# One bank table for the whole attention, halved last sums, and added negated means in a fused attention and feed-forward kernel

**Profile.** One profiled execution on the slowest core, in us unless ns is written; L12 is line 12 of the kernel. 1 busy time (PEld: TensorE's weight loads), 2 busy tenths in 40 slices (PEclk: granted clock), 3 DMA queues, 4 the chain that ended last, 5 costly groups with the idle time before them and its releaser, 6 DMA issues.

```text
span 339.6 us, 6606 instructions
## 1 busy us (share of the span) xinstructions
PE 316.8 (93%) x2208; PEld 280.6 (83%) x2208; DVE 246.9 (73%) x708; ACT 236.0 (69%) x543; POOL 230.4 (68%) x316
## 2 busy tenths in 40 slices
PE   3789798799999999999989999999999999999894
PEld 3577386688999898999988889999999989998783
DVE  3587799689897676998856688776746657875475
ACT  3589886676676697986767786846839998862250
POOL 4979654966588895795987856878677268773101
PEclk9799999999999999999999999999999999999998
DMA  7991052004034000011000001020000000000011
GB/s 193 391 377 61 0 147 72 0 2 142 0 101 118 0 18 2 0 32 33 3 1 0 2 2 32 2 48 2 0 2 0 3 1 3 0 2 0 2 62 62
DMA packets 17456, 16.28 MB, mean 48 GB/s; under 512 B 9104, under 2 KB 14864, under 8 KB 17424
## 3 DMA queue, kind: packets, MB, share of 16 engines
q1 hardware_dynamic: 16864, 15.61, 14.9%
q10 hardware_dynamic: 560, 0.26, 0.3%
HBM read 12.85 MB, written 1.05 MB: 41 GB/s over the span
## 4 chain that ended last, share of the span: by engine, by line
PE 57%; POOL 19%; ACT 9%; issue 7%; DVE 6%; DMA 1%; POOLq 0%; DVEq 0%; ACTq 0%
PE pb L1804 37%; POOL xn L442 6%; PE pb L2030 6%; PE pb L2082 5%; POOL sm L516 3%; POOL rstd L436 3%; PE pb L2125 2%; ACT sm L811 2%; PE pb L1879 2%; POOL xb L481 2%; POOL step L522 1%; DMA xa<-in_x 1%; ACT oT_hi L824 1%; PE pb L1971 1%; ACT pT_hi L818 1%
## 5 line engine op out<-in xcount | busy, mean ns | idle before, releaser
L516 POOL TENSOR_SCALAR sm<-sm,srec,mask_all 128x256 f32<-128x256 f32 x128 | 70.1, 561 | 44.7 <-DVE srec L1352 44.6
L811 ACT ACTIVATE sm<-sm,smin 128x256 f32<-128x256 f32 x128 | 63.8, 502 | 10.3 <-DVE smin L1346 9.5
L1346 DVE CUSTOM_DVE_ANT_0 sm<-pb,mask_all 128x256 f32<-128x256 f32 x128 | 48.3, 418 | 5.8 <-PE pb L1804 5.5
L1356 DVE TENSOR_TENSOR pT_lo<-pb,pT_hi 128x512 fp32r<-128x512 f32 x64 | 43.2, 684 | 6.6 <-ACT pT_hi L818 6.2
L818 ACT ACTIVATE pT_hi<-pb 128x512 fp32r<-128x512 f32 x64 | 37.0, 592 | 11.4 <-PE pb L2030 11.1
L1804 PE MATMUL pb<-ctx_hi,q_hi 128*128 128x256 f32 x128 | 38.5, 301 | 0.1
L1804 PE MATMUL pb<-n_hi,oT_hi 128*128 128x256 f32 x128 | 38.5, 301 | 0.0
L1804 PE MATMUL pb<-xT_hi,m_hi 128*128 128x256 f32 x128 | 37.8, 296 | 0.1
L1804 PE MATMUL pb<-xT_lo,m_hi 128*128 128x256 f32 x128 | 36.1, 282 | 0.0
L1804 PE MATMUL pb<-xT_hi,m_lo 128*128 128x256 f32 x128 | 36.1, 282 | 0.0
L2030 PE MATMUL pb<-identf,sm 128*128 128x128 f32 x256 | 35.5, 274 | 0.6 <-POOL sm L516 0.6
(11 more groups left out here) (188 smaller groups left out, 956.4 us busy)
## 6 DMA issues: line engine op xcount, KB each, us to landing
w_raw<-in_w SPq DMA_DIRECT2D x4, 576.0 KB, 4.5
wraw<-in_wgvT SPq DMA_DIRECT2D x4, 512.0 KB, 8.7
wraw<-in_woutT SPq DMA_DIRECT2D x2, 512.0 KB, 10.2
out<-xb SPq DMA_DIRECT2D x4, 256.0 KB, 2.2
xa<-in_x SPq DMA_DIRECT2D x3, 256.0 KB, 7.3
xb<-in_ctxT SPq DMA_DIRECT2D x2, 256.0 KB, 5.4
stage<-in_wk SPq DMA_DIRECT2D x1, 512.0 KB, 11.0
wqo_first<-in_wq SPq DMA_DIRECT2D x1, 512.0 KB, 9.0
```

Of the source, the lines that this page charges most:

```text
L516: g.tensor_scalar(sm[:, n % 2, k, :], sm[:, n % 2, k, :], srec[:, n % 2, k:k + 1], mask_all[:, b, S:S + 1], ALU.mult, ALU.mult).then_inc(n ...
L811: a.activation(sm[:, n % 2, k, :], sm[:, n % 2, k, :], ACT.Exp, bias=smin[:, n % 2, k:k + 1], scale=-1.0, accum_out=ssum[:, n % 2, k:k + 1 ...
L1346: v.tensor_tensor_reduce(out=sm[:, n % 2, k, :], in0=bank(1 + k // 2)[:, (k % 2) * S:(k % 2 + 1) * S], in1=mask_all[:, b, 0:S], scale=1.0, ...
L1356: v.tensor_tensor(pT_lo[:, c, :], bank(3 + c), as_f32(pT_hi[:, c, :]), ALU.subtract).then_inc(pT_lo_done, 1)
```

**Timings so far.**

- median of 3 runs: 341.55 us (341.51 to 342.88)
- profiled execution: time, span: 341.42 us, 339.6 us
- PE (TensorE matmul) busy: 316.8 us, 93%
- DVE (VectorE) busy: 246.9 us, 73%
- ACT (ScalarE) busy: 236.0 us, 69%
- POOL (GpSimd) busy: 230.4 us, 68%
- mean granted TensorE clock: 0.991
- chain that ended last: PE, POOL, ACT, issue, DVE: 57%, 19%, 9%, 7%, 6%
- of that chain: normalised rows on POOL (L442): 6%

**Task.**

```python
x = x + _L0_xattn_ref(_layernorm(x), ctx_1024, Wq, bq, Wk, bk)
x = x + _L0_ffn_ref(_layernorm(x), w_norm, w_gv, w_out)      # 8-bit activations, ternary weights
x = x + _L1_xattn_ref(_layernorm(x), ctx_1024, mask, Wq, Wk, Wv, Wo)
x = x + _L1_ffn_ref(_layernorm(x), gate_w, up_w, down_w, gate_scale, up_scale, down_scale)

def _layernorm(x, axis=-1, eps=1e-05):
    m = jnp.mean(x, axis=axis, keepdims=True)
    v = jnp.var(x, axis=axis, keepdims=True)
    return (x - m) / jnp.sqrt(v + eps)

# _L1_xattn_ref
q = (text_hidden @ Wq).reshape(B, T_text, N_HEADS, HEAD_DIM).transpose(0, 2, 1, 3)
scores = jnp.einsum('bhtd,bhsd->bhts', q, k) / scale
attn = jax.nn.softmax(jnp.where(mask, scores, -jnp.inf), axis=-1)
out = jnp.einsum('bhts,bhsd->bhtd', attn, v)      # then @ Wo

# _L1_ffn_ref
gate = jax.nn.silu(_quantized_matmul(x, gate_w, gate_scale))
up = _quantized_matmul(x, up_w, up_scale)
return _quantized_matmul(gate * up, down_w, down_scale)
```

**Change tried.**

- PASSING gets entries for the attention too: queries ("q"), scores ("s"), turned probabilities ("pT") and context sums ("ctx"), and for the second half of the last gate and up products. All of them take their bank from the table, over banks 0 to 5 and 7; the output sums keep bank 6. The waits on fixed banks are dropped for the wait in `passing`.
- The down sums of the last feed-forward are made in two halves of two row tiles each, each half with a bank and a semaphore of its own (down_ps, down2_ps).
- DVE writes the negated mean nmean beside the mean; GpSimd adds it where it subtracted the mean, and adds hadd where it subtracted it.
- The order of the functions on every engine's program, and of the loads, is another one. The amount of work is the same otherwise.

The diff, cut to its core:

```diff
-        y_added = sem("y_added")
+        y_added, down2_ps = sem("y_added"), sem("down2_ps")
...
-        PASSING = [("context", 0, 7), ("project", 0, 5), ("project", 1, 4), ("xn", 0, 7), ("xn", 1, 5), ("energy", 0, 3),
-                   ("project", 2, 2), ("energy", 1, 7), ("context", 1, 0), ("energy", 2, 6), ("probs", 0, 4), ("mean", 0, 5),
...
+        PASSING = [("context", 0, 3), ("project", 0, 0), ("xn", 0, 5), ("energy", 0, 6), ("project", 1, 3), ("project", 2, 7),
...
+                   ("rows", 0, 5), ("vo", 5, 1), ("value", 5, 3), ("q", 0, 4), ("qk", 5, 6), ("qk", 6, 2), ("s", 0, 5),
+                   ("s", 1, 4), ("q", 1, 7), ("q", 2, 5), ("s", 2, 4), ("s", 3, 6), ("vo", 6, 0), ("value", 6, 4), ("qk", 7, 7),
+                   ("vo", 7, 3), ("pT", 0, 1), ("pT", 1, 0), ("s", 4, 5), ("s", 5, 6), ("q", 3, 1), ("q", 4, 0),
+                   ("value", 7, 2), ("ctx", 0, 6), ("pT", 2, 5), ("pT", 3, 4), ("s", 6, 3), ("s", 7, 1), ("ctx", 1, 4),
...
-                    "rows4": (x4T_lo_done, n + 1), "gate4": (g4_done, n + 1), "up4": (fuse_done, n + 1)}[what]
+                    "q": (q_lo_done, n + 1), "s": (sm_done, 2 * (n + 1)), "pT": (pT_lo_done, n + 1), "ctx": (oT_lo_done, n + 1),
+                    "rows4": (x4T_lo_done, n + 1), "gate4": (g4_done, n + 1) if n < KI else (silu4_done, n + 1), "up4": (fuse_done, n + 1)}[what]
...
-                    g.tensor_scalar(dst[:, t, :], src[:, tt, :], mv[:, tt, 0:1], rstd[:, 0, tt:tt + 1],
-                                    ALU.subtract, ALU.mult).then_inc(done, 1)
+                    g.tensor_scalar(dst[:, t, :], src[:, tt, :], nmean[:, tt:tt + 1], rstd[:, 0, tt:tt + 1],
+                                    ALU.add, ALU.mult).then_inc(done, 1)
...
-                g.tensor_tensor(hadd[:, tiles(b)], rstd[:, 0, tiles(b)], mv[:, tiles(b), 0], ALU.mult).then_inc(base_step, 1)
+                g.tensor_tensor(hadd[:, tiles(b)], rstd[:, 0, tiles(b)], nmean[:, tiles(b)], ALU.mult).then_inc(base_step, 1)
...
-                    g.tensor_scalar(xb[:, t, :], xa[:, t, :], hfac[:, t:t + 1], hadd[:, t:t + 1], ALU.mult, ALU.subtract).then_inc(base_done, 1)
+                    g.tensor_scalar(xb[:, t, :], xa[:, t, :], hfac[:, t:t + 1], hadd[:, t:t + 1], ALU.mult, ALU.add).then_inc(base_done, 1)
...
-                a.activation(fuse[:, c - KI, :], bank(c % 2), ACT.Silu, scale=gsc4[:, c - KI:c - KI + 1]).then_inc(silu4_done, 1)
+                act.wait_ge(down2_ps, c - KI + 1)
+                a.activation(fuse[:, c - KI, :], bank(passing_bank("gate4", c)), ACT.Silu, scale=gsc4[:, c - KI:c - KI + 1]).then_inc(silu4_done, 1)
...
+                v.tensor_scalar(nmean[:, sl], mv[:, sl, 0], -1.0, None, ALU.mult)
...
-                    v.tensor_tensor_reduce(out=sm[:, n % 2, k, :], in0=bank(1 + k // 2)[:, (k % 2) * S:(k % 2 + 1) * S],
+                    v.tensor_tensor_reduce(out=sm[:, n % 2, k, :], in0=bank(passing_bank("s", 2 * n + h))[:, (k % 2) * S:(k % 2 + 1) * S],
...
-                dve.wait_ge(down_ps, KI * (h + 1) if n == 0 or h == 0 else KI * (h + 1) + 1)
+                dve.wait_ge((down_ps, down2_ps)[n], KI * (h + 1))
...
             def queries(n):
                 b, i = divmod(n, PAIRS)
-                if n >= 1:
-                    pe.wait_ge(q_lo_done, n)
                 if i == 0:
                     pe.wait_ge(xT_lo_done, b + 1)
                 if b == 0:
                     pe.wait_ge(m_lo_done, i + 1)
-                if n == 0:
-                    left, count = left_bank(last_passing(0))
-                    pe.wait_ge(left, count)
+                at = passing("q", n)
                 tok = slice(b * TOK, (b + 1) * TOK)
                 for h in range(2):
                     head = slice(h * P, (h + 1) * P)
-                    last = product(bank(0)[:, h * TOK:(h + 1) * TOK],
+                    last = product(bank(at)[:, h * TOK:(h + 1) * TOK],
                                    [(m_hi[:, i, k, head], m_lo[:, i, k, head], xT_hi[:, k, tok], xT_lo[:, k, tok]) for k in range(KD)])
                 last.then_inc(q_ps, 1)
 
@@ -2002,44 +2030,29 @@
                 b = n // PAIRS
                 keys = slice(b * S, (b + 1) * S)
                 pe.wait_ge(q_lo_done, n + 1)
-                if n == 0 and h == 0:
-                    left, count = left_bank(last_passing(1))
-                    pe.wait_ge(left, count)
-                if n == 0 and h == 1:
-                    left, count = left_bank(last_passing(2))
-                    pe.wait_ge(left, count)
-                if n >= 1:
-                    pe.wait_ge(sm_done, 4 * (n - 1) + 2 * h + 2)
+                if h == 0 and n % (2 * PAIRS) == 0:
+                    pe.wait_ge(ctx_lo_done, b // 2 + 1)
+                at = passing("s", 2 * n + h)
                 for t in range(TB):
                     rows = slice(h * TOK + t * P, h * TOK + (t + 1) * P)
-                    last = product(bank(1 + h)[:, t * S:(t + 1) * S],
+                    last = product(bank(at)[:, t * S:(t + 1) * S],
                                    [(q_hi[:, rows], q_lo[:, rows], ctx_hi[:, keys], ctx_lo[:, keys])])
                 last.then_inc(s_ps, 1)
 
             def probs4(n, c):
                 pe.wait_ge(norm_done, 4 * (n + 1))
-                if n == 0 and c == 0:
-                    left, count = left_bank(last_passing(3))
-                    pe.wait_ge(left, count)
-                if n == 0 and c == 1:
-                    left, count = left_bank(last_passing(4))
-                    pe.wait_ge(left, count)
-                if n >= 1:
-                    pe.wait_ge(pT_lo_done, SC * (n - 1) + c + 1)
+                at = passing("pT", SC * n + c)
                 for k in range(4):
-                    last = t_.transpose(bank(3 + c)[:, k * P:(k + 1) * P], sm[:, n % 2, k, c * P:(c + 1) * P], identf[:])
+                    last = t_.transpose(bank(at)[:, k * P:(k + 1) * P], sm[:, n % 2, k, c * P:(c + 1) * P], identf[:])
                 last.then_inc(pT_ps, 1)
 
             def contexts(n, c):
                 b = n // PAIRS
                 if n == 0 and c == 0:
                     pe.wait_ge(cr_lo_done, 2)
-                    left, count = left_bank(last_passing(5))
-                    pe.wait_ge(left, count)
-                if n >= 1 and c == 0:
-                    pe.wait_ge(oT_lo_done, n)
                 pe.wait_ge(pT_lo_done, SC * n + c + 1)
-                last = product(bank(5), [(cr_hi[:, b * SC + c, :], cr_lo[:, b * SC + c, :], pT_hi[:, c, :], pT_lo[:, c, :])],
+                at = passing("ctx", n) if c == 0 else passing_bank("ctx", n)
+                last = product(bank(at), [(cr_hi[:, b * SC + c, :], cr_lo[:, b * SC + c, :], pT_hi[:, c, :], pT_lo[:, c, :])],
                                start=c == 0, stop=c == SC - 1)
                 if c == SC - 1:
                     last.then_inc(oT_ps, 1)
@@ -2087,475 +2100,476 @@
                 pe.wait_ge(x4T_lo_done, 2 * (c // KI + 1))
                 if c == 0:
                     pe.wait_ge(w8_done, GATE_UP_PIECES)
-                if c < KI:
-                    at = passing("gate4", c)
-                else:
-                    at = c % 2
-                    if c < KI + 2:
-                        pe.wait_ge(q_lo_done, STEPS)
-                        pe.wait_ge(sm_done, 4 * STEPS)
-                    else:
-                        pe.wait_ge(silu4_done, c - 1)
+                at = passing("gate4", c)
                 wide4(gate8, c, bank(at)).then_inc(g4_ps, 1)
 
             def up4(c):
-                if c < KI:
-                    at = passing("up4", c)
-                else:
-                    at = (2, 7)[c % 2]
-                    if c == KI:
-                        pe.wait_ge(sm_done, 4 * STEPS)
-                    if c == KI + 1:
-                        left, count = left_bank(last_passing(7))
-                        pe.wait_ge(left, count)
-                    if c >= KI + 2:
-                        pe.wait_ge(fuse_done, c - 1)
+                at = passing("up4", c)
                 wide4(up8, c, bank(at)).then_inc(u4_ps, 1)
 
-            def down(c):
+
+            def down(c, n):
                 h, i = divmod(c, KI)
                 pe.wait_ge(f_lo_done, c + 1)
-                if c == 0:
+                if c == 0 and n == 0:
                     pe.wait_ge(w8_done, B * EIGHTS)
-                    pe.wait_ge(pT_lo_done, SC * STEPS)
-                if c == KI:
+                    left, count = left_bank(last_passing(3))
+                    pe.wait_ge(left, count)
+                if c == 0 and n == 1:
+                    left, count = left_bank(last_passing(4))
+                    pe.wait_ge(left, count)
+                if c == KI and n == 0:
+                    left, count = left_bank(last_passing(5))
+                    pe.wait_ge(left, count)
+                if c == KI and n == 1:
                     pe.wait_ge(x3_done, B)
-                for t in range(TH):
```

(278 more changed lines are left out.)

892 lines of the change are left out of this document (435 added, 457 removed), and 32 rows, old and new, of the table PASSING.

**Estimate beforehand.** The prediction took the tensor engine to bound the attention, with idle time at the ends; 341.55 - 3.5 (cheaper GpSimd tiles) - 0.65 (halved last sums) - 1.5 (banks and order at the end) = 335.9 us, range 330.5 to 340.3 us.

**Effect.** The edit saved 2.9% of the run time.

The kernel after takes 331.77 us (331.62 to 332.5), the one before 341.53 us in the same comparison: a ratio of 0.971, 95% interval 0.968 to 0.974, or 9.76 us less. The prediction was 335.9 us, in a range of 330.5 to 340.3 us.

The account below looks back on a forecast made before the run.

Parts of the forecast that it names:

- The price of the tile: GpSimd normalised row tiles: add-and-multiply taken at multiply-multiply's 561 ns instead of 1231 ns, saving about 0.67 us per tile.
- The gain from it: TensorE's waits for normalised row tiles, 7.4 us: cheaper tiles shrink them by at most 6.5 us, counted as 3.5 us.
- The discount: Opening waits for row tiles: some of the at most 6.5 us turns into waits for arriving input and weights, leaving 3.5 us.
- the ceiling: The part of GpSimd's saving the end feels is bounded by TensorE's waits for these tiles, 7.4 us.
- The banks and the order at the end: Last gate and up products take any free bank; with new order around last rows, 1.5 of 4.91 us idle.
- The prediction's first statement: Attention, 120 to 160 us: TensorE busy 39.94 of 40 us, so new banks have nothing to fill there.
- The halved last sums: Kernel's end: first half scaled while the second is summed, taking one evacuation of about 0.65 us off.
- The way to the other side: Attention: rotating banks delay scores and turned probabilities, 0.1 us in 64 half steps; 6.4 us back, near 342.5 us; slower 0.09.
- the largest term: Cheaper GpSimd tiles shorten TensorE's waits for normalised rows: 3.5 us off the time.

**Why the prediction was right, and where its steps missed.**

**The main cause.** Nearly the whole gain is one operation on GpSimd: a tile of normalised rows made by add-and-multiply with the negated mean instead of subtract-and-multiply with the mean. With that edit alone, in the old order and with the old banks, the kernel took 332.9 us against 341.5 us, 8.6 us less; with everything but that edit it took 340.7 us. The edit alone for the 24 row tiles gave about 8 us, for the 8 residual tiles about 1 us.

**The price of the tile** was read right. The prediction took the 561 ns of another GpSimd instruction of the same size, with two per-partition factors, as the price of add-and-multiply. It came out at 594 ns for 16 tiles and 553 ns for 8, from 1231 and 1221 ns. With the addition alone GpSimd's busy time fell by 20.7 us, where the prediction had some 21 us. Writing the negated mean took 16 DVE instructions of 0.24 us; with the addition alone DVE's busy time was 1.5 us longer (248.4 instead of 246.9 us).

**The gain from it was sized too small**, and this is the first step that failed. The prediction held that the end feels only what TensorE visibly waited for these tiles, 7.4 us, allowed at most 6.5 us of it, and counted 3.5 us after a discount for input still in flight. Measured: 8.6 us. Two things were wrong. The discount was: with the edit alone those waits shrank by 6.0 us, from 7.4 to 1.4 us, and the wait for the context's load stayed as it was (4.1 and 4.0 us). And the ceiling was none: GpSimd works through its list in order, so a slow tile also holds up what stands behind it. In the first 20 us four pairs of slow row tiles held up the first probabilities, which started at 15.5 instead of 18.9 us with the edit alone; TensorE's wait for them, 1.1 us, is gone, and it is gone too when only the row tiles are made by the addition. The wait for the hidden rows, which DVE makes, fell from 1.8 to 0.5 us, and this comes from the residual tiles: it is 0.5 us when only they are made by the addition and 1.6 us when only the row tiles are. A wait listed under another name can be the same delay. Against that stood a new wait of 1.9 us for ScalarE's copy of the first projections. These four changes come to 6.5 us of the 7.5 us by which the span of the profiled execution shrank; what the rest is stays open.

**The banks and the order at the end** were given 1.5 us of the 4.91 us that TensorE is idle in the last 19.6 us, and this step failed as well. The idle time was misread: 4.90 us of it lie behind the end of the last matmul (334.70 us of a span of 339.6 us), where neither a bank nor the order of matmuls can fill anything. From the transposes of the last normalised rows to the end of the last matmul it takes 19.4 us in the kernel after, and 19.3 us in the kernel with the addition and the new opening but the old banks and the old order at the end: no gain.

**The order of the opening** had no term in the sum. Up to the first queries it is worth 2.5 us with the slow subtraction, and 1.3 us with the fast addition by the medians (332.9 to 331.6 us; the single runs, 332.3 to 333.9 and 331.5 to 332.5 us, just overlap). The likely reason, not tested further, is that a part of what it filled was idle time that the addition removes anyway. The rest of the change, that is the attention's rotating banks (0 to 5 and 7, and for three pieces ahead of the first output sums also bank 6), the order inside the attention and the halved last sums, adds nothing to that: 331.6 us without it, 331.8 us with it, within the spread of the runs. The prediction's first statement, that new banks have nothing to fill in the attention, fits this: from 80 to 300 us TensorE was idle for 2.5 us before, and is idle for 0.7 us with the addition and the new opening on the fixed banks.

**The halved last sums** were given 0.65 us. No run changes them alone, but the time behind the last matmul does not depend on the rest: it is 4.9 to 5.0 us in the traces of all six kernels without halved sums, and 4.0 us in both with them (the kernel after, and the same with the slow subtraction). So they bring about 0.9 us at the end. The chain before and after (start us, us):

```profile
330.86 3.37 PE pb L2125 x28
334.24 0.02 issue
334.26 1.30 DVE y L1402 x2
335.56 0.02 issue
335.58 1.26 DVE xb L1408
```

And in the kernel after:

```profile
320.11 5.76 PE pb L2129 x48
325.88 0.02 issue
325.90 0.70 DVE y L1434
326.60 0.02 issue
326.62 0.69 DVE xb L1440
```

Behind the end of the last matmul (334.70 and 325.88 us) the span went on for 4.9 us before and for 4.0 us after. One scaling fell out, as predicted, and the last addition went from 1.26 to 0.69 us, which was not. Since the time as a whole did not gain from the change behind the opening, about as much must be lost elsewhere. The traces show where, beside the kernel with the addition and the new opening alone: the first queries start at 56.04 us in the kernel after and at 56.36 us in the other, but the transposes of the last normalised rows at 306.44 and 305.50 us. In the attention TensorE is idle for 1.3 us more, 0.9 us of it for the low part of the output weights (n_lo, made on GpSimd), whose place in GpSimd's list moved behind normalising, and 0.4 us for a transfer of turned weights. And the last pair of normalised tiles takes 1.74 instead of 1.09 us, as it now runs beside a subtraction on DVE. None of these three is a wait for a bank. What the banks by themselves cost or bring is not shown: the new order with the attention's fixed banks was not tried.

**The way to the other side**, evacuations that hold up rotating banks by 0.1 us in each of 64 half steps, with 6.4 us given back (335.9 + 6.4 is 342.3 us; the prediction has 342.5 us), did not occur in the kernel after: none of its listed waits is for a score or a turned probability to leave its bank. With the slow subtraction the rest of the change costs 1.7 us (338.96 us with the new opening alone, 340.67 us with all but the addition). There such waits are listed, 1.2 us in two, one of them 0.96 us at 70.18 us: a product of the first feed-forward, which shared no bank with a score before, waits until DVE has masked the score that stands in its bank.

So the direction and the range held, and the mechanism behind the largest term was the right one. The sizes did not: the terms were 3.5 + 0.65 + 1.5 = 5.65 us where 9.8 us were measured. The runs show 8.6 us for the addition, 1.3 us for the opening, which had no term, and nothing for the rest together, in which 0.9 us won at the end are lost again before it. The 4.1 us between 335.9 and 331.8 us lay within the range because the range was wide.

**What to carry to other kernels.**

Before reordering a kernel, look at the price of one instruction of each kind on GpSimd beside others of its size: two groups of the same shape at 561 and 1231 ns pointed to a gain of 8.6 us for an edit of a few lines. When sizing what a cheaper instruction on an in-order engine brings, don't stop at the waits that name it; follow the list behind it to the next instructions that another engine waits for. Before giving idle time at the end to a new order, look where the last matmul ends: what lies behind it can't be filled. And a gain of reordering can shrink once a slow instruction is gone: here 2.5 us became 1.3 us.

**What the runs showed of the hardware.**

**The operation sets GpSimd's price.** In a tensor-scalar instruction of 128x256 float32, subtract-then-multiply took 1.22 to 1.24 us and add-then-multiply 0.55 to 0.59 us; for the residual tiles multiply-then-subtract took 1311 ns and multiply-then-add 643 ns in the old order, 1222 and 552 ns in the new one, with the same operands but for the sign. That is 2.0 to 2.2 times; the residual tiles read the same tiles in both forms, so there it is the operation alone. Two-input instructions do not show it: at 128x288, adding (L524) took 805 ns and subtracting (L528) 807 ns. Of the one-input ones left, max-then-multiply on 128x288 with two constants still takes 1.18 us, and multiply-then-multiply with two constants at the same size 0.43 us.

**GpSimd and DVE adding from SBUF at the same time.** In the last microseconds of the kernel before both add an output tile, from SBUF to SBUF:

```profile
335.04 1.26 POOL L543 TENSOR_TENSOR xb<-y,xb 128x512 f32<-128x512 f32 x1 [19.90 <-DVE y L1402]
335.58 1.26 DVE L1408 TENSOR_TENSOR xb<-y,xb 128x512 f32<-128x512 f32 x1
```

GpSimd's takes what it takes alone (1.27 us after); DVE's, which began 0.54 us later, takes 1.26 instead of 0.69 us. In the kernel after GpSimd is done at 326.51 us and DVE's addition starts at 326.62 us, alone. DVE's scaling from PSUM ran beside GpSimd's addition at its usual 0.69 us. The Trainium skill, page "SBUF — State Buffer", section "Who interferes with whom", states that a DVE instruction with two SBUF inputs contends with a GpSimd instruction that reads SBUF, and one with at most one such input does not; the trace agrees in both. The pair of normalised tiles at the end shows it from the other side: DVE's subtraction from two SBUF tiles began at 304.31 us, and GpSimd's pair, which began at 304.65 us, took 1.74 instead of 1.09 us.

**TensorE's clock in the opening.** Before, the granted clock was 0.97 from 12 to 13 us, 0.50 (1.2 GHz) from 13 to 16 us, 0.82 to 17 us and 1.00 (2.4 GHz) behind. TensorE had stood idle from 10.27 to 12.52 us. With the negated mean alone it stood idle for 1.9 us up to 15.66 us, and the clock was 0.50 from 17 to 19 us. With the row tiles alone, and in the kernel after, it was idle for less than 1.2 us at a time there, and the clock stayed at 1.00. It is no part of the main cause: the kernel with the negated mean alone had the low stretch too and was still 8.6 us faster.
